# Eight sequences written out in place of a loop over pairs

## The edit

The helper that walks the sequences, called by all five engines in all five blocks, no longer makes a loop. It writes the step out eight times with n a constant; parity and the count of sequences that follow have the values that they had.

```diff
 def over_sequences(eng, count, step):
 
 
-    with eng.Fori(0, count // 2 - 1) as pair:
-        step(pair * 2, 0, 2)
-        step(pair * 2 + 1, 1, 2)
-    step(count - 2, 0, 1)
-    step(count - 1, 1, 0)
+    for n in range(count):
+        step(n, n % 2, min(2, count - 1 - n))
```

## The computation

```
x = x + xattn(layernorm(x), ctx, mask)          # 16 heads of 32, 77 keys, softmax, W_Q W_K W_V W_O
h = layernorm(x)
for l in range(2):
    q, k, v = split(shift_token(h) @ wqkv[l])   # 8 heads of 64, l2norm, scales, rotary with decay
    h = h + local_attention(q, k, v) @ wo[l]    # windows of 256, looks back one window
    t = layernorm(shift_token(h)) * g + b
    a, c = split(t @ w1[l] + b1[l])             # hidden width 1365
    h = h + (a * gelu(c)) @ w2[l] + b2[l]
x = x + h
```

## The kernel as it stood

| what | value |
|---|---|
| time, median of 3 | 3437.54 us (3436.91 to 3441.52) |
| profiled execution, its time and span | 3441.4 us, 3439.7 us |
| busy: PE, PEld, DVE, ACT, POOL | 96%, 75%, 47%, 37%, 28% of the span |
| instructions in the profile | 54153, of them 18464 matmuls and 18464 weight loads |
| instruction fetch | queue q8 179 packets, 2.93 MB; queue q14 118 packets, 0.97 MB |
| granted TensorE clock | 0.989 mean |
| cross block, first reciprocal of sequences 0, 1, 3, 5 starts at | 61.41, 121.41, 245.47, 369.73 us |
| local attention of layer 0, first reciprocal of sequences 0, 1, 3, 5 | 572.88, 657.02, 826.92, 996.60 us |
| MLP of layer 0, result additions of sequences 1 and 6 | 1416.70, 1881.98 us |
| PE at 1418.65 us, first matmul of sequence 2 of that MLP | idle 1.21 us before it, released by "issue" |
| busy in 1686 to 1778 us | PE 91.63 of 92.00 us |

### One profiled run, no edit

How to read it: one execution, slowest core, us unless ns; L and a number is a source line. 1 busy time by engine, 2 the same in 40 slices (tenths; PEclk the granted TensorE clock), 3 DMA queues, 4 the chain that set the end, 5 groups by cost and what they waited for, 6 DMA issues and landing times. The chain is left out here.

```text
span 3439.7 us, 54153 instructions
## 1 busy us (share of the span) xinstructions
PE 3317.7 (96%) x18464; PEld 2568.1 (75%) x18464; DVE 1618.6 (47%) x3570; ACT 1259.2 (37%) x3138; POOL 980.1 (28%) x851
## 2 busy tenths in 40 slices
PE   7999998999999989999999999999999899999998
PEld 5777776777777778787888767777777787878886
DVE  4565666555555653233233165555556433233231
ACT  4455455555555511111111155555554111111111
POOL 2121115444444471000000054444443710111110
PEclk9999999999999999999999999999999999999999
DMA  2111221000000130000000110000002311111100
GB/s 89 63 53 47 70 72 63 26 26 26 26 26 26 53 108 31 32 31 31 31 31 18 44 48 26 27 26 26 26 26 56 104 31 31 31 32 31 31 13 13
DMA packets 106005, 137.58 MB, mean 40 GB/s; under 512 B 21994, under 2 KB 50650, under 8 KB 105708
## 3 DMA queue, kind: packets, MB, share of 16 engines
q1 hardware_dynamic: 101100, 125.29, 11.1%
q0 software_dynamic: 4608, 8.39, 1.6%
HBM read 83.33 MB, written 50.33 MB: 39 GB/s over the span
## 5 line engine op out<-in xcount | busy, mean ns | idle before, releaser
L19 PE MATMUL up_mlp<-hT_hi_mlp,w_hi_mlp 128*128 128x512 f32 (+1 forms) x1408 | 552.2, 392 | 12.8 <-DVEq L1545 7.1
L20 PE MATMUL up_mlp<-hT_lo_mlp,w_hi_mlp 128*128 128x512 f32 (+1 forms) x1408 | 549.8, 390 | 0.0
L21 PE MATMUL up_mlp<-hT_hi_mlp,w_lo_mlp 128*128 128x512 f32 (+1 forms) x1408 | 549.6, 390 | 0.0
L1560 DVE SCALAR_TENSOR_TENSOR u_mlp<-up_mlp,b_col_shared,gelu_mlp 128x512 f32<-128x512 f32 (+1 forms) x176 | 132.0, 750 | 874.1 <-ACT gelu_mlp L1494 874.0
L1494 ACT ACTIVATE gelu_mlp<-up_mlp,b_col_shared 128x512 f32<-128x512 f32 (+1 forms) x176 | 121.3, 689 | 986.7 <-PE up_mlp L21 986.6
L1075 ACT ACTIVATE prob_att<-score_att,low_att 128x384 f32<-128x384 f32 (+2 forms) x512 | 273.5, 534 | 246.1 <-DVE low_att L1144 187.7
L1144 DVE CUSTOM_DVE_ANT_0 score_att<-s_bank_att,mask_att,rnorm_att 128x384 f32<-128x384 f32 (+2 forms) x512 | 247.3, 514 | 234.1 <-PE s_bank_att L986 168.6
L897 POOL TENSOR_TENSOR rot_cos_att<-raw_att,tab_att 128x512 f32<-128x512 f32 x128 | 168.2, 1314 | 548.1 <-ACT raw_att L1053 548.0
L19 PE MATMUL gen_att<-w_hi_att,hT_hi_att 128*128 128x512 f32 x768 | 318.2, 414 | 5.7 <-DVE hT_lo_att L1118 3.1
L19 PEld LDWEIGHTS up_mlp<-hT_hi_mlp,w_hi_mlp 128*128 128x128 f32 (+1 forms) x1408 | 260.6, 185 | 79.4 <-DVE hT_lo_mlp L1552 11.0
L21 PEld LDWEIGHTS up_mlp<-hT_hi_mlp,w_lo_mlp 128*128 128x128 f32 (+1 forms) x1408 | 260.7, 185 | 60.5
(11 more groups left out here) (170 smaller groups left out, 6001.6 us busy)
## 6 DMA issues: line engine op xcount, KB each, us to landing
stage_shared<-in_L_ffn_w_dram SPq DMA_DIRECT2D x60, 256.0 KB, 3.5
x_cross<-in_x_dram SPq DMA_DIRECT2D x8, 1024.0 KB, 6.2
out_dram<-x_cross SPq DMA_DIRECT2D x32, 256.0 KB, 2.1
z<-z_cross SPq DMA_DIRECT2D x32, 256.0 KB, 2.1
rows_shared<-z SPq DMA_DIRECT2D x8, 1024.0 KB, 5.7
z_att<-z SPq DMA_DIRECT2D x8, 1024.0 KB
y<-rows_shared SPq DMA_DIRECT2D x32, 256.0 KB, 2.0
y<-z_att SPq DMA_DIRECT2D x32, 256.0 KB, 2.1
```

Of the source, the lines that this page charges most:

```text
L19: pe.matmul(out, lhs_hi, rhs_hi, start=first, stop=False)
L20: pe.matmul(out, lhs_hi, rhs_lo, start=False, stop=False)
L21: return pe.matmul(out, lhs_lo, rhs_hi, start=False, stop=last)
L1560: dve.scalar_tensor_tensor(out=u[0:r, :], in0=bank[pair_of(p, place(c, last))][0:r, :], scalar=b1_col[0:r, 0, c:c + 1], in1=gelu[0:r, :], ...
```

## On the chip

New time over old: 0.9943, so faster.

The kernel after takes 3420.19 us (median of 5, 3416.55 to 3422.54) against 3437.54 us (median of 5, 3435.34 to 3441.52) in the same comparison. The ratio is 0.9943, with a 95% interval of 0.9931 to 0.9954: faster by about 0.6%.

A forecast was written before the change was run, and what follows sets the result against it. TensorE was taken as the bound, busy 91.63 of 92.00 us inside an MLP sequence. Savings of 4.7 us (cross), 6.1 us (attention) and 7.0 us (MLP) led to 3420 us; the text given states no range.

The forecast's parts named there:

- five block terms: Savings forecast per block: 4.7 us in the cross block, 3.0 in each of two attention blocks, 3.5 in each of two MLP blocks.
- the cross block was put at 4.7 us: Cross block: sequences 0 to 2 (124.36 us) and 2 to 4 (123.21 us) become 121.43 us each, saving 2.9 and 1.8 us.
- the four layer blocks were put at 13.1 us: Two attention and two MLP blocks: removing their jumps back saves 6.1 us in attention and 7.0 us in the MLP.
- the time of sequences 4 to 6, 121.43 us: Cross block before: a pair with no jump between, taken as the time of each pair once written out.
- The register arithmetic costs nothing on the path.: Attention: 84.14 us a sequence without a jump, in the loop and over its exit alike, so only the jump costs.
- The jumps of the layer blocks: Jumps back in attention and MLP blocks, two per block: removal saves 1.4 and 1.6 us in attention, 1.6 and 1.9 in MLP.
- The worry that a longer program would stream at a cost: Whole kernel: fetching the longer written-out program costs a microsecond per written-out sequence, ending at 3460 us; no chance is given.

## Looking back

### Why the sum was right and its terms were not

**The main cause.** What the loop cost was the fetch of the code that a jump back lands on. Without it the kernel takes 17.4 us less (20.4 us of span in the profiled executions, 14.4 us of them in the cross block). A jump that was taken held TensorE's sequencer for 3.3 to 5.1 us, and one that fell through for 83 ns. With the loop kept in full but each jump announced at the head of its turn, the branch took at most 0.38 us and the kernel 3423.4 us, against 3440.6 us for the loop without that on the same chip; with no jump at all but the registers kept it took 3416.2 us. The packets agree: in the kernel before each of TensorE's ten jumps has a packet of q8 inside it, and with the jumps announced none has. With registers on both sides 3.90 MB were fetched with jumps and 3.40 MB without. The packets of q8 are 16.4 KB each (2.47 MB in 151 after), those of q14 8.2 KB. Which code a packet holds the traces don't say; that it is the code behind the jump is inferred from its place.

**The total.** The forecast was 3420 us and 3420.19 us was measured. That only the jump costs, and not the registers, was right for the whole. But the number was a sum of five block terms, and these were off in both directions: the cross block was put at 4.7 us and gained 14.4 us, while the four layer blocks were put at 13.1 us and gained 6.0 us. So it is in part luck that the total came out so close.

**The cross block, mis-sized.** The step that failed was to take the time of sequences 4 to 6, 121.43 us, as that of a written-out pair, because no jump lies between them. Sequences 4 and 5 are the loop's third turn, so nearly all of that pair is still the loop's code with its registers. Written out, it takes 118.64 us. Three pairs at 2.8 us less are 8.4 us, most of the missing 9.7 us. In the kernel before, VectorE's row statistics in that pair waited 1.33 us for the load of x, and TensorE, after a wait of 1.93 us for the exponentials, ran a stretch at half clock (0.50 from 370 to 373 us, 0.87 over 13 us).

The runs size this. With no jump but with the registers kept the cross block ended at 513.9 us, and at 513.6 us in both other runs that kept registers on VectorE, GpSimd and SyncE without a long pause of ScalarE. With constants on these three it ended at 509.2, 509.9 and, with the loop on TensorE alone, 510.6 us. TensorE's waits for the exponentials in the block go the same way: 11.1 to 11.6 us in the first three, 8.3 to 9.4 us in the other three. So some 4 us of this block's gain go with the constants of those engines, not with TensorE's or ScalarE's jumps. The time isn't lost at the same places in each run: sequences 4 to 6 took 120.9 us with registers and no jump, but 118.7 us with the announced loop, which has registers too. How registers make the exponentials late isn't shown. SyncE's issue of the load of x is no explanation: with addresses in registers it took 1.18 us at the load for the pair above but 0.41 us at two of the six in the loop, and with constants 0.43 us at four of the same six and 1.18 us at another:

```profile
357.69 1.18 SPq L273 DMA_DIRECT2D x_cross<-in_x_dram  x1
...
286.36 1.18 SPq L270 DMA_DIRECT2D x_cross<-in_x_dram  x1
```

The first of these rows is from the kernel before, the second from the kernel after. ScalarE's two jumps are the larger part of the block's gain: with the loop on ScalarE alone the block ended 7.8 us later than written out, and TensorE's waits for the exponentials were 14.4 us.

**"The register arithmetic costs nothing on the path."** True of the whole and not of its parts. With the registers kept and no jump the kernel took 3416.2 us, no more than written out. But the cross block paid 4 us for them, and an attention sequence is the faster with them: 84.14 us in the kernel before and 84.30 us written out. The kernel before had this already: the forecast took its sequence 5 to 6 (84.14 us) as written out, but most of that stretch is loop code, and from 6 to 7, which is written out, it is 84.30 us (1080.74 to 1165.04 us). Why constants make a sequence 0.16 us longer stays open; it is seen wherever VectorE, GpSimd and SyncE are written out.

**The jumps of the layer blocks, right in size, given back in part.** The forecast put 1.4 to 1.9 us on each. Matmul by matmul, the lag of the kernel before behind the kernel after grew by 1.1 to 1.5 us at each of the four jumps of the MLP blocks and by 1.4 to 1.8 us at three of the four jumps of the attention blocks; at the fourth it grew by 4.1 us, with a half-clock stretch behind it (0.50 from 2349.7 to 2353.0 us). That is 14.1 us, near the 13.1 us of the forecast. TensorE's idle at the four jumps of the MLP blocks was 4.2 us in all before and none after, and with the loop on TensorE alone it was 3.6 us again. But over half of that was given back, nearly all of it in the attention blocks: the longer sequences make 1.3 us a block, and there was more half clock where these blocks begin, which took 2.0 and 4.3 us off the lag. The granted clock over their first 76 us was 0.94 and 0.93 before, 0.90 and 0.88 after. A second execution of the kernel after shows the same 0.90 and 0.88, and the kernel without jumps but with registers 0.92 twice, so it is more than a chance of one execution; what in the change causes it isn't shown.

**Fetching.** The worry that a longer program would stream at a cost, and so end at 3460 us, came to nothing: 3.18 MB were fetched in place of 3.90 MB. The argument for this in the forecast, from the 72 bytes fetched for each executed instruction of the kernel before, held. The microsecond for each written-out sequence in that worry was the author's estimate, and no run shows it.

### What to carry to other kernels

A loop on an engine can cost some 3 us of fetching at each jump back (here 3.3 to 5.1 us of TensorE's sequencer, 2.5 to 3.8 us of ScalarE and VectorE). Here it did where a turn was 322 instructions of that engine or longer, and it did not where a turn was 198 or shorter; what lies between was not run. Whether the pause shows depends on who waits for that engine at that moment: here TensorE in the MLP blocks, ScalarE's exponentials in the cross block. Announcing the jump at the head of the turn bought nearly all of that back and keeps the program short.

When a part of a kernel serves as the price of the change, check that it is really in the form that the change gives, and free of the rest: here a pair without a jump was still loop code, and waits for transfers and half-clock stretches in it were counted as if they would stay.

### What the runs showed that had not been expected

- A pause of 2.7 us of TensorE, at a place where it is otherwise dense, was followed by matmuls at a granted clock of 0.50 (169 to 175 us): two of s_bank_cross took 1.39 us there and 0.73 us at 177.85 us. In the kernel before, the lag of its matmuls behind those of the kernel after grew by 2.7 us in the pause at the first jump and by 2.5 us more in the 9 us behind it; at the second jump by 2.7 and 1.7 us.
- A branch record of ScalarE or VectorE in the kernel before is 40 to 68 ns long even where the engine's next instruction comes some 3 us later. Only TensorE's record holds the pause; for ScalarE in the cross block it shows as idle time before its next work, put down to "issue".
- The loop gave ScalarE six more table loads (ten against four). In the announced loop they are all still there, and that kernel as a whole took 3 to 5 us more than the two runs of the written-out one.
